# Attention with a layer behind it: values of the first batch projected in the prologue, loads, weights and an identity moved

### What does this kernel compute?

```python
q, k, v = (x @ w.T for w in (w_q, w_k, w_v))          # per head
q, k = rope(q), rope(k)
att = softmax(q @ k.T / sqrt(HD))
x = layernorm(x + (att @ v) @ w_o.T)
base = x @ W_base + b_base
h = relu(x @ W_enc[n] + b_enc[n]); recon = h @ W_dec[n] + b_dec[n]   # n = 0..7
a = connected_idx[argmin_n(mean((recon - x) ** 2))]
adapter = relu(x @ W_down[a] + b_down[a]) @ W_up[a] + b_up[a]
x = layernorm(x + base + adapter)
```

### What was edited?

The two projections of values of batch 0 move from units 0 and 3 into the prologue, behind projection 3; projections 4 and 5 from units 3 and 6 to units 0 and 3. 12 instead of 29 zero matmuls stand at u = 0. The decoder weights and the constants are loaded by the sync queue ahead of the stacks; encoder weights, `woT` and `W_base` behind them. The high parts of those four weights move to units 19 to 24 of ScalarE, the low parts of the values' weights and of `wo` from VectorE to GpSimd, the identity is added to `W_base` behind rotations 4 and 5 of GpSimd, and the gram product moves from unit 16 to unit 12.

```diff
--- before.py
+++ after.py
@@ -83,11 +83,11 @@
 
 
 
-QK_AT = (-4, -3, -2, -1, 3, 6, 22, 34, 42, 53)
-V_AT = ((3, 0), (25, 26))
-GRAM_AT = 16
-
-GRAM_READ, CONSTS_AT = 22, 44
+QK_AT = (-6, -5, -4, -3, 0, 3, 22, 34, 42, 53)
+V_AT = ((-1, -2), (25, 26))
+GRAM_AT = 12
+
+GRAM_READ, CONSTS_AT = 18, 44
 RESIDUAL_AT = 48
 ADAPTERS_AT = 70
 
@@ -101,15 +101,15 @@
 PIECES = {"qk": 6, "v": 6, "gram": BLOCKS, "encode": 4, "score": 5, "loss": 2, "finish": 2}
 
 
-WEIGHTS_LOW_AT = (24, 41, 27)
-ROPE_AT, WEIGHTS_AT, X_AT = (3, 15, 19), (0, 4, 5), 15
+WEIGHTS_LOW_AT = (16, 24, 41, 27)
+ROPE_AT, WEIGHTS_AT, X_AT = (7, 9), (19, 21, 22, 24), 11
 
 STACK_AT = (22, 33, 39, 50, 58, 67)
 
 QK_READ, ROTATE, HIGH, MIDDLE = PIECES["qk"], PIECES["qk"] + 2, PIECES["qk"] + 7, PIECES["qk"] + 9
 LAST = (B - 1, 1)
 
-PROLOGUE_WARM = (9, 29)
+PROLOGUE_WARM = (9, 12)
 
 
 def ffn_at(b, j):
@@ -320,7 +320,7 @@
         zero_st = sem("zero_st")
         xlo_st = [sem(f"xlo_st{b}") for b in range(B)]
         wlo_st = sem("wlo_st")
-        wvolo_st = sem("wvolo_st")
+        wvlo_st = sem("wvlo_st")
         wbase_st = sem("wbase_st")
 
 
@@ -443,22 +443,24 @@
             load_qk(KEY, 1)
             load_raw(sp, 0, wvT)
             sp.dma_start(idn[:, :], ident).then_inc(idn_in, 16)
-            load_raw(sp, 1, woT)
-            load_raw(sp, 2, W_base)
+            load_raw(sp, 4, decT)
+            sp.dma_start(small[:, :], consts).then_inc(const_in, 16)
+            sp.dma_start(cidi[:, :], cidx).then_inc(const_in, 16)
+            sp.dma_start(wups[R + 1:R + 2, :], b_base).then_inc(const_in, 16)
             for m in DVE_ROPE:
                 stack(sp, m, [t for t in ROWS if t not in POOL_ROWS.get(m, ())], stack_in)
 
             for c in range(EC):
                 sp.wait_ge(xlo_st[0], c + 1)
                 load_x(1, c)
-
             sp.wait_ge(one_st, 1)
             sp.dma_start(ks[STACK:STACK + MROWS, :, :, :].rearrange("p b h s -> p (b h) s"),
                          one[:, :].unsqueeze(1).to_broadcast([MROWS, B * H, S])).then_inc(one_in, 16)
-            sp.dma_start(small[:, :], consts).then_inc(const_in, 16)
-            sp.dma_start(cidi[:, :], cidx).then_inc(const_in, 16)
-            sp.dma_start(wups[R + 1:R + 2, :], b_base).then_inc(const_in, 16)
             stack(sp, POOL_ROPE[0], ROWS, stack_in)
+            load_raw(sp, 3, encT)
+            load_raw(sp, 1, woT)
+            load_raw(sp, 2, W_base)
+
             for u in range(END):
                 for q in range(QUARTERS):
                     if u == maxima_at(q) + 1:
@@ -470,7 +472,7 @@
                     adapters()
                 if u == RESIDUAL_AT:
 
-                    sp.wait_ge(wlo_st, len(RAW) - 2)
+                    sp.wait_ge(wlo_st, len(RAW) - 1)
                     was_emptied(sp, ("wb",))
                     sp.dma_start(x1[:, :, :, :].rearrange("p b t e -> p (b t) e"),
                                  x.rearrange("b (t p) e -> p (b t) e", p=P)).then_inc(res_in, 16)
@@ -532,20 +534,21 @@
             for k, (w, whole) in enumerate(((wq, wq_raw), (wk, wk_raw))):
                 pool.wait_ge(wqkhi_st, k + 1)
                 low(w[:, LO, :, tok(1)], whole[:, :, tok(1)], w[:, HI, :, tok(1)], wqklo_st)
-            for m, rows in POOL_ROWS.items():
-                stack(pool, m, rows, pool_stack_in)
-            load_raw(pool, 3, encT)
-            load_raw(pool, 4, decT)
-            add_identity()
+            stack(pool, 0, POOL_ROWS[0], pool_stack_in)
+
+            pool.wait_ge(whi_st, 1)
+            low(wv[:, LO], wv_raw, wv[:, HI], wvlo_st)
+            stack(pool, 1, POOL_ROWS[1], pool_stack_in)
             pool.wait_ge(trig_in, 16 * 2)
             rotate(POOL_ROPE[0])
             low_x(1)
             for m in POOL_ROPE[1:3]:
                 rotate(m)
+            add_identity()
             for u in range(END):
                 for k, at in enumerate(WEIGHTS_LOW_AT):
                     if u == at:
-                        low_weight(k + 2)
+                        low_weight(k + 1)
                 for m in POOL_ROPE[3:]:
                     if u == QK_AT[m] + ROTATE:
                         rotate(m)
@@ -689,13 +692,16 @@
             high_part(0)
             middle_part(0)
             high_weight(0)
-            high_weight(1)
             high_part(1)
             middle_part(1)
             high_part(2)
             for piece in range(3):
                 store_qk(3, piece)
             middle_part(2)
+            for j in (1, 0):
+                store_v(0, j)
+            high_part(3)
+            middle_part(3)
             for u in range(END):
                 if 0 <= u // UNITS - LAG < SLOTS:
                     exp(u // UNITS - LAG, u % UNITS)
@@ -704,24 +710,24 @@
                         store_o(g)
                 for b in range(B):
                     for j in range(2):
-                        if u == V_AT[b][j] + PIECES["v"]:
+                        if b and u == V_AT[b][j] + PIECES["v"]:
                             store_v(b, j)
                 if u == GRAM_READ:
                     store_gram()
                     store_wb()
                 if u == X_AT:
                     high_x(1)
-                for m, at in zip(POOL_ROPE, ROPE_AT):
-                    if m in (4, 5) and u == at:
+                for m, at in zip(POOL_ROPE[1:3], ROPE_AT):
+                    if u == at:
                         for piece in range(3):
                             store_qk(m, piece)
-                    if u == at + 3:
+                    if u == at + 7:
                         high_part(m)
-                    if u == at + 5:
+                    if u == at + 9:
                         middle_part(m)
                 for k, at in enumerate(WEIGHTS_AT):
                     if u == at:
-                        high_weight(k + 2)
+                        high_weight(k + 1)
                 for m in POOL_ROPE[3:]:
                     if 0 <= u - QK_AT[m] - QK_READ < 3:
                         store_qk(m, u - QK_AT[m] - QK_READ)
@@ -999,16 +1005,10 @@
             turn(2, 3)
             low_part(1)
             leave(2)
-            for k in range(2):
-                w, whole = RAW[k]
-                dve.wait_ge(whi_st, k + 1)
-                nc.vector.tensor_tensor(w[:, LO], whole, w[:, HI].bitcast(F32),
-                                        ALU.subtract).then_inc(wvolo_st, 1)
+            low_part(2)
             for u in range(END):
                 if u < UNITS * SLOTS:
                     maximum(u // UNITS, u % UNITS)
-                if u == 1:
-                    low_part(2)
                 for q in range(QUARTERS):
                     if u == maxima_at(q):
                         negate(q)
@@ -1155,7 +1155,7 @@
                 step = ("v", b, j)
                 ps = begin(step, piece)
                 if not (b or piece):
-                    pe.wait_ge(wvolo_st, 1)
+                    pe.wait_ge(wvlo_st, 1)
                 if b and not piece:
                     for c in range(EC):
                         pe.wait_ge(xlo_st[b], c + 1)
@@ -1202,7 +1202,7 @@
                 pe.wait_ge(o_st, 4 * (2 * b + j + 1))
                 if not (b or j or t):
 
-                    pe.wait_ge(wlo_st, len(RAW) - 2)
+                    pe.wait_ge(wlo_st, len(RAW) - 1)
                 for g in range(H // GROUP):
                     ins = nc.tensor.transpose(ps[:, tok(g)], oT[:, g, tok(t)], idn[:, :])
                 end(ins, step)
```

### What does the profiler show before the change?

One profiled execution on the slowest core, in us unless ns is written; L12 is line 12 of the kernel. 1 busy time (PEld: TensorE's weight loads), 2 busy tenths in 40 slices (PEclk: granted clock), 3 DMA queues, 4 the chain that ended last, 5 costly groups with the idle time before them and its releaser, 6 DMA issues.

```text
span 222.2 us, 4252 instructions; the slowest of 8 cores (216.3 to 222.2 us)
## 1 busy us (share of the span) xinstructions
PE 199.2 (90%) x1574; PEld 134.1 (60%) x1574; DVE 144.4 (65%) x327; ACT 121.9 (55%) x261; POOL 62.6 (28%) x76
## 2 busy tenths in 40 slices
PE   7798949999999898998999999899998999999990
PEld 2563743768544344553487755368767656999870
DVE  3587828666687785888873798976483450257345
ACT  2346254346898789685565655857446488303110
POOL 2066625747666673641000000100000110011003
PEclk9999975579999999999999999999999999999996
DMA  4935973020048155059000000000000001000102
GB/s 103 303 95 156 237 158 112 17 55 3 4 120 248 38 142 143 4 152 182 4 0 3 0 3 3 0 4 1 0 3 1 3 0 50 0 0 4 47 0 94
DMA packets 16088, 13.86 MB, mean 62 GB/s; under 512 B 3666, under 2 KB 14867, under 8 KB 16003
## 3 DMA queue, kind: packets, MB, share of 16 engines
q1 hardware_dynamic: 15588, 12.09, 20.3%
q0 software_dynamic: 480, 1.51, 2.5%
HBM read 6.12 MB, written 1.05 MB: 32 GB/s over the span
## 4 chain that ended last, share of the span: by engine, by line
PE 64%; DVE 15%; DMA 7%; ACT 5%; issue 5%; POOL 1%; SPq 1%; DVEq 0%; ACTq 0%
PE work L1058 27%; PE ps_o L1058 13%; PE ps_m L1058 11%; PE ps_s L1058 11%; DVE mx L798 7%; DMA x<-decT 4%; DMA oT<-wkT 3%; ACT pr L569 3%; PE work L1176 1%; DVE x L875 1%; DVE xraw L926 1%; POOL rstd L523 1%; DVE bn L860 1%; ACT turning L562 1%; PE work L1217 1%
## 5 line engine op out<-in xcount | busy, mean ns | idle before, releaser
L798 DVE TENSOR_REDUCE mx<-ps_m 128x1 f32<-128x512 f32 x128 | 85.8, 686 | 38.3 <-PE ps_m L1058 36.9
L569 ACT ACTIVATE pr<-ps_s 128x512 f32<-128x512 f32 x128 | 74.8, 599 | 42.0 <-PE ps_s L1058 40.7
L1058 PE MATMUL ps_m<-ks,qs 96*128 96x512 bf16 x128 | 52.7, 413 | 4.3 <-DVE mx L798 2.5
L1058 PE MATMUL ps_s<-qs,ks 98*128 98x256 bf16 x256 | 49.9, 278 | 3.7 <-ACT pr L569 3.3
L523 POOL TENSOR_TENSOR rstd<-ve,mhalf 128x1 f32<-128x1 f32 x16 | 8.5, 548 | 112.5 <-DVE ve L870 112.5
L1058 PE MATMUL work<-xt,wqkv 128*128 128x512 f32 (+1 forms) x60 | 28.8, 552 | 4.7 <-ACT vs L562 2.9
L1058 PEld LDWEIGHTS ps_s<-qs,ks 98*128 98x128 bf16 x256 | 17.9, 99 | 24.2 <-ACT pr L569 11.7
L1058 PE MATMUL ps_o<-pr,vs 128*17 128x256 f32 x512 | 30.7, 380 | 0.0
L1058 PEld LDWEIGHTS ps_o<-pr,vs 128*17 128x17 f32 x512 | 13.4, 97 | 14.1 <-issue 4.5
L1058 PEld LDWEIGHTS ps_m<-ks,qs 96*128 96x128 bf16 x128 | 12.9, 101 | 14.1 <-DVE mx L798 9.4
L1058 PEld LDWEIGHTS work<-xt,wqkv 128*128 128x128 f32 x60 | 14.2, 254 | 8.3 <-ACT vs L562 3.1
(11 more groups left out here) (134 smaller groups left out, 249.7 us busy)
## 6 DMA issues: line engine op xcount, KB each, us to landing
ks<-parts SPq DMA_DIRECT2D x22, 128.0 KB, 2.4
qs<-parts SPq DMA_DIRECT2D x12, 128.0 KB, 2.3
qs<-parts SPq DMA_DIRECT2D x21, 64.0 KB, 2.0
xraw<-xT SPq DMA_DIRECT2D x4, 256.0 KB, 6.0
x<-x SPq DMA_DIRECT2D x1, 1024.0 KB, 5.7
out<-x SPq DMA_DIRECT2D x4, 256.0 KB, 2.2
turning<-wup SPq DMA_DIRECT2D x1, 520.0 KB
x<-encT POOLq DMA_DIRECT2D x1, 512.0 KB, 7.2
```

The source lines that it names most:

```text
L569: nc.scalar.activation(pr[:, i % PR_RING, k % 2, 2 * (k // 2):2 * (k // 2) + 2, :], ps_s[:, k % 2, :, :], ACT.Exp, scale=float(HD) ** -0.5 ...
L798: nc.vector.tensor_reduce(mx[:, h // HC, k % 2, h % HC:h % HC + 1], ps_m[:, k % 2, :], AX_X, ALU.max).then_inc(mx_st, 1)
L1058: return nc.tensor.matmul(dst, lhsT, rhs, start=first, stop=last, skip_group_check=True)
```

### How fast was the old version?

| what | value |
|---|---|
| median of 3 runs | 224.09 us (223.35 to 224.28) |
| the profiled execution | 224.05 us, span of its slowest core 222.2 us |
| TensorE, VectorE, ScalarE, GpSimd busy | 90%, 65%, 55%, 28% of the span |
| spans of the eight cores | 216.3 to 222.2 us |
| one maximum (VectorE, 128x512) | 0.686 us |
| one exponential (ScalarE, 128x512) | 0.599 us |
| encoder and decoder weights, GpSimd queue, from issue to landing | 7.2 and 8.8 us |
| ScalarE converts the decoder weights | 29.14 to 30.20 us |
| ScalarE empties the bank of the first values | 30.10 to 30.68 us |
| bank of projection 3 emptied | 21.38 us |
| GpSimd, rotation 3 (three steps, 512 wide) | 21.96 to 25.89 us |

### What did the forecast say?

After TensorE's stall, the GpSimd chain was to bound the first exponential, ending near 45.2 instead of 49.4 us; that 4.2 us gain carried to the end gives 224.1 - 4.2 = 219.9 us, range 216.0 to 223.5.

### Did it help?

The kernel now needs 1.3% less time.

The changed kernel takes 221.31 us (median of 4) where the kernel before takes 224.06 us on the same chip: a ratio of 0.987 with a 95% interval of 0.983 to 0.991, 2.75 us less. The forecast was 219.9 us in a range of 216.0 to 223.5.

What follows compares the result with a forecast made beforehand.

Steps and rivals of the forecast that it cites:

- The wait for the bank of the first values goes away: TensorE's 2.92 us stall before 30.73, blamed on value projections whose bank ScalarE empties late, was to be removed.
- the 17.4 us at a granted clock of 0.60: Kernel before, from 30.73 to first scores at 48.12: about 17.4 us on 24 units of maxima, 0.69 us each on VectorE alone.
- Values take 3 to 5 us of the prologue: Value projections, replacing 17 of 29 zero matmuls, were to take 3 to 5 us behind the values' low part at about 16.
- The units still start near 22.4 to 23: Despite value projections in the prologue, the maxima were still to start near 22.4 to 23 us.
- Without a stall 22 units end at 38 to 39: With no stall and TensorE at full clock, 22 units were to end at 38 to 39 us.
- GpSimd's chain becomes the limit: Third rotation from 21.4, low part of x to 33, two rotations to 42, identity to 43; first exponential ends near 45.2.
- The shift of the first exponential reaches the end: Work behind 60 us is TensorE-bound and keeps its order, so the 4.2 us gain was to reach the end.
- The way to a slower kernel: TensorE idling near 39 and 44 lowers the clock as scores begin: eight units add 9 us, 229 us; slower had chance 0.09.

### Why was the prediction right in direction and somewhat too large?

**The main cause.** The time is that of the slowest core. Before, that was the core whose first exponential came last, and the change put another chain in front of the first exponential. Before, it waited for TensorE: a stall behind late decoder weights (2.92 us on the slowest core, 1.1 to 2.8 on six others), then units at a low granted clock (0.60 on the slowest core). These differed from core to core, so it started between 42.7 and 48.8 us. After, it waits for GpSimd and ScalarE, whose 15.1 us from the copy of x of the second batch on are equal on all cores: it starts between 44.8 and 46.2 us. The latest start came 2.64 us earlier, the median 0.1 us later, and 2.64 is nearly all of the 2.75 us measured.

**How much of it is narrowness.** Over all compared executions the eight spans of one execution were on average 4.5 and 5.4 us apart before (12 and 16 executions on two chips), 2.0 us after (3 executions); their mean fell by 0.8 to 1.0 us and the slowest by 1.7 to 2.1, so about half of the gain is that the cores lie closer together. That this counts is seen in the kernel before with only its encoder and decoder weights converted late: the mean span fell to 218.3 us, as low as the changed kernel's 218.2, but the cores stayed 4.6 us apart, the slowest took 220.5 us on average against 219.2, and the kernel 222.4.

**What lies behind the first exponential got shorter too.** In the profiled executions the mean core started its first exponential 0.2 us later than before and needed 0.7 us less from there to its end. Three cores of the changed kernel (0, 3 and 6) have a stretch of about 3.5 us at the lower level of the granted clock (0.50, 1.2 of 2.4 GHz) near 102 us; they need 173.2 to 173.7 us, the other five 172.2 to 172.4. Core 3, then core 5 over the same time:

```profile
101.80:105.30 3.50, 3.50 (x18) 1.71 (x20) 2.77 (x6) 2.28 (x7) 0.00 (x0) 0.52 0.05 13
101.80:105.30 3.50, 3.23 (x37) 1.74 (x39) 3.46 (x8) 2.45 (x7) 0.00 (x0) 1.00 0.05 11
```

Those three are the three slowest cores (219.2 to 219.4 us). Before, seven cores had such a stretch, four at the first scores and three near 100 us, and needed 173.3 to 173.8 us; the one without needed 172.4. So a stretch of 3.5 us at the lower clock among the dense scores costs a core about 1.2 us. Why it falls on some cores and not on others with the same work and the same short idle times before it is not shown.

**Neither part does it alone.** With the values in the prologue and nothing else, the kernel took 227.5 us against 223.4, as TensorE waits 5.95 us for a low part that VectorE makes last. With the encoder and decoder weights converted late and nothing else, the ratio was 0.998 (0.994 to 1.002), no gain shown: the stall moves to unit 16, where TensorE waits 3.45 us for a stack. With all of the change but its part on the values it took 223.9 against 223.4: the first exponentials are close together but 0.5 us later in the median, and on the slowest core TensorE idles 3 us between the scores of the second and the third unit and then runs at a granted clock of 0.52 for 6 us. With only the gram product put back the gain stays (221.6 against 223.4). The moved loads, the identity and the conversion of `wo` were not taken apart.

**The wait for the bank of the first values goes away:** right, 2.92 us before, none after. It was not a projection of values that stood there, as the prediction reads it, but projection 5, whose bank still held the first values. Its reading of what followed was off as well: it spread the 17.4 us at a granted clock of 0.60 over 24 units of maxima, but seven of them were done before the stall ended, and 17 units took the 17.4 us, about 1.0 us each against the 0.69 of a maximum alone. The forecast sum does not use this number.

**Values take 3 to 5 us of the prologue, from about 16:** right, 3.39 us from 16.43. **The units still start near 22.4 to 23:** right for the median core, a little early for the slowest. They start at 23.16 on the slowest core, and at a median of 22.8 against 21.9 before on all cores. The term that was missing is the price of the low part on GpSimd. It runs beside VectorE's rotation of the first keys, whose last addition takes 0.89 to 1.28 us on the eight cores of the changed kernel and 0.69 on all cores before. First GpSimd, then VectorE, after:

```profile
14.98 1.30 POOL L488 TENSOR_TENSOR wqkv<-hT,wqkv 128x512 fp32r<-128x512 f32 x1
```

```profile
15.56 1.28 DVE L784 TENSOR_TENSOR turning<-turning 128x512 f32<-128x512 f32 x1
```

With the low part back on VectorE that addition took 0.69 us again on all eight cores, and the units started at a median of 21.9. The Trainium skill, page "SBUF — State Buffer", section "SBUF: two separate sides", has a port pair that VectorE (with two inputs from SBUF, against a GpSimd operation that reads SBUF) and GpSimd share as a lock held for the whole instruction. By that rule VectorE would wait for GpSimd's end at 16.28 and then take its own 0.69, to 16.97; it ended at 16.84, so the trace agrees within 0.13 us.

**Without a stall 22 units end at 38 to 39:** wrong, there was one. The stack of rotation 3 was not priced: TensorE waits 1.84 us for it at unit 16, its granted clock then falls to 0.50, and unit 22's projection starts at 42.15, behind a wait of 0.63 us for the gram bank, which ScalarE reads at 41.34 (near 41, as forecast). It cost nothing, since the first exponential waits for ScalarE.

**GpSimd's chain becomes the limit and the first exponential ends at 45.2 instead of 49.4:** the mechanism is right, link by link, the size is not. It ended at 46.77. Of the 1.6 us, 0.84 is the start of rotation 3 (22.24 instead of the 21.4 that was taken over from the kernel before, and so mostly the unpriced late start above), about 0.4 the later end of rotation 3 and of the low part of x (34.28 against 33, less the 0.84), 0.4 the two rotations (4.6 and 4.9 us against 4.4 each), and 0.1 the step from the identity to ScalarE and its two conversions; the identity took 0.2 less. Hence 2.6 us instead of 4.2.

**The shift of the first exponential reaches the end:** right on the slowest core, 2.64 us there and 2.75 in the time. What was not seen is that the core in the profile was no typical one: on the other seven the first exponential moved by anything from 0.7 us earlier to 2.3 us later, and the time fell as far as it did because the time is a maximum.

**The way to a slower kernel (a lower clock just when scores begin, 9 us):** in the change it came about for the first two units alone. The clock was 0.50 from 43.62 to 46.77 us, where the first exponential waited for ScalarE anyway, and 0.97 in the six microseconds behind that. With the values back at units 0 and 3 and all else as changed it did come about, 0.50 to 0.72 in the six microseconds from the first exponential on against 0.85 to 1.00, and what lies behind the first exponential took 1.5 us more in the mean, not 9. With zero matmuls from unit 16 on, which brought TensorE early to its wait, it did on five of the eight cores (0.72). The clock ahead of the first exponential was of no account in the changed kernel: held at 1.00 by zero matmuls, it left the exponential 15.1 us behind the copy of x, and the time at 221.9 us. The Trainium skill, page "TensorE: Matmul & The Clock Gate", section "What's actually happening", says that "the default state is throttled, and activity releases the throttle"; the rows of the slowest cores agree, in that the clock fell in or behind the stalls of 1.84 to 5.95 us named here and came back among the dense scores; behind the wait for the first exponential with zero matmuls (1.0 to 2.1 us) three of the eight cores stayed at 1.00.

### What carries over to other kernels?

Where the time is that of the slowest of several cores, compare the same event on all cores before pricing a change: a chain of fixed length in place of one that varies may gain by its narrowness alone. When one wait is taken away, look for the next thing that the same unit needs (here a stack at unit 16), and for what the engine that takes over the work disturbs. In this kernel idle time of TensorE cost something where its own dense work begins, and nothing in a stretch that other engines carried; ask which of the two a wait stands in before filling it.

### What did the runs show of the hardware?

Small VectorE operations can last as long as a GpSimd operation beside them: one on 128x16 float32 values took 1.26 us in the changed kernel and 1.29 in the kernel with three conversions behind the first exponentials, each ending within 0.03 us of the end of GpSimd's. Another of the same shape took 1.31 us in the latter and 0.15 in the changed kernel, where it fell on the seam between two GpSimd operations. And the distance from the copy of x to the first exponential was 15.09 to 15.11 us on the eight cores of the changed kernel and 15.10 to 15.12 us with zero matmuls added: ScalarE and GpSimd repeat themselves that exactly while TensorE's granted clock in the same stretch is 0.50 in the one and 1.00 in the other.
